# A graph layer's node stage in 49 steps of 1024 nodes in place of 98 of 512, with W1 as 64-row products

## The chip, the core and the metric

The kernel runs on one core of one Trainium2 chip. The core's engines are TensorE (PE, whose weight loads are listed as PEld), VectorE (DVE), ScalarE (ACT), GpSimd (POOL) and SyncE (SP); they have instruction streams of their own and wait for each other through semaphores. The metric is the device time of one execution in microseconds. The profile is one execution taken by the hardware profiler.

## What is computed

A graph layer over N = 50000 nodes with 64 features and 50000 edges, sorted by their target node: messages from edges, a softmax over the edges of a node, their weighted sum, then two linear layers with a layer norm between, a residual and a last layer norm.

```python
msg = jax.nn.relu(x[src] + edge_attr) + EPS
m = jax.ops.segment_max(msg, dst, num_segments=N)
e = jnp.exp(msg - m[dst])
denom = jax.ops.segment_sum(e, dst, num_segments=N)
agg = jax.ops.segment_sum(e / denom[dst] * msg, dst, num_segments=N)
out = agg + x
h = out @ W1.T + b1                                # W1: 128 x 64
h = jax.nn.relu(_layer_norm(h, g1, be1))           # over the 128 features of h
y = h @ W2.T + b2                                  # W2: 64 x 128
return _layernorm(x + y, axis=-1)                  # over 64 features
```

## The kernel before

The program has three parts. A preparation of some 35 us sorts out indices and constants. The edge stage works in 49 steps of 2 x 512 edges, of which POOL gathers x[src] with one indirect DMA per 128 edges; it writes one row per pair of nodes that has edges to `seg_rows` in DRAM. The node stage, which the change is about, starts when all these rows are stored.

Before, the node stage takes 98 steps of 512 nodes, four nodes to a partition. `pipeline` unrolls the steps in turns of eight; `slot.step(-k)` in an engine's `nodes` function means the step that started k steps ago, so the order in which such blocks stand in `nodes` is the engine's fixed order within a step. No scheduler moves anything. For each step:

- SP loads x into one of eight slots of `x_in` (L450); POOL gathers rows of `seg_rows` into one of four slots of `agg`, two indirect DMAs of 128 rows per step (L519).
- DVE adds the two into `o_sum` (L825). PE turns it with two 128x128 transposes (L982), and ACT copies the result to `o_t` (L1103). In `o_t` the 64 features of even nodes lie in partitions 0 to 63, those of odd nodes in 64 to 127.
- PE multiplies by W1 (L974), one product per half. Each uses all 128 rows: `w1_t` holds W1 in the 64 rows of its half and zeros in the other 64. W1 is centered beforehand, so that the mean over h is already taken off.
- ACT squares h + b1 (L1098); PE multiplies the squares by a matrix of 1/128 (L966), so that the variance stands in every partition; ACT takes Ln and then Exp with -0.5 (L1091, L1093); DVE scales h (L816); ACT applies g1, be1 and Relu (L1080).
- PE starts y with a product of three rows that adds b2 (L954, bf16) and multiplies by W2, four products of 64 columns (L958).
- DVE adds x to y into `z` (L829), sums (L832), centers (L834); ACT squares (L1085); DVE sums that (L841); ACT takes Ln and Exp of 128x4 values (L1108, L1111); DVE scales into `res` (L849); SP stores it (L458).

An fp32 product is shown in the profile as two MATMUL instructions, each with a weight load; here they are called its passes. A transpose is one. PSUM has eight banks of 512 fp32 values per partition; h has four slots of one bank each, `ot_ps` and `var_ps` one bank each, y two.

Some tiles of the node stage lie in buffers of the edge stage, and the profile shows them by the name of that buffer: `agg` as log_d, `x_in` as x_src, the squares as below, the inverse deviation as e_exp, the scaled h as e_msg, `z` and `res` as row_out.

Of the kernel before, what the change touches and what calls it, by code (L numbers as in the profile page):

```python
# [21 lines left out]
P = 128  # L22
C = 64
G = 4
GROUP = P * G
EPS = 1e-07
# [3 lines left out]
ALU = mybir.AluOpType  # L30
# [54 lines left out]
def gnn_resnorm(nc, x, src, dst, edge_attr, W1, b1, g1, be1, W2, b2, out):  # L85
# [8 lines left out]
    NB = -(-N // GROUP)  # L94
    NC = 2 * NB
# [4 lines left out]
    SUMS_MADE = 7  # L100
    BLOCKS_FOUND = 11
    PAIRS_FOUND = 12
    MERGED = 10
    RE = 4
# [3 lines left out]
    tail_nodes = (N - (NB - 1) * GROUP) // G  # L108
    assert (N - (NB - 1) * GROUP) % G == 0

# [3 lines left out]
    with ExitStack() as ctx:  # L114
# [45 lines left out]
        w1_t = sb("w1_t", [P, 2, P])  # L160
        w2_t = sb("w2_t", [P, C])
        b1_c = sb("b1_c", [P, 1])
        b2_row = sb("b2_row", [3, G, C])
        b2_rest = sb("b2_rest", [3, 2, G, C])
        b2_cut = sb("b2_cut", [3, 3, G, C], BF16)
        b2_sum = sb("b2_sum", [3, 2, G, C])
        b2_part = sb("b2_part", [3, G, C], BF16)
# [5 lines left out]
        x_src = sb("x_src", [P, RE, G, 2, C])  # L173
        attr = sb("attr", [P, RE, G, 2, C])
        same_bc = sb("same_bc", [P, RE, GROUP])
        state = sb("state", [P, 3, RE * GROUP + 1])
        below = sb("below", [P, 2, GROUP])
        e_exp = sb("e_exp", [P, 2, GROUP])
        e_msg = sb("e_msg", [P, 2, GROUP])
        log_d = sb("log_d", [P, 2, GROUP])  # L180
# [14 lines left out]

        codes = sb("codes", [P, NB, 2], I32)
        code_part = sb("code_part", [P, 2, NB, 2], I32)
        odd_has = sb("odd_has", [P, NB, 2])
        some = sb("some", [P, NB, 2])
        upto = sb("upto", [P, NB, 2])  # L200
# [3 lines left out]
        pair_row = sb("pair_row", [P, NB, 2], I32)  # L204
        agg = log_d[:, :, :].rearrange("p s n -> p (s n)").rearrange("p (r k c) -> p r k c", r=4, k=G)

        x_in = x_src[:, :, :, :, :].rearrange("p t k h c -> p (t k h c)").rearrange("p (r k c) -> p r k c", r=R, k=G)
        o_sum = sb("o_sum", [P, 2, G, C])
        o_t = sb("o_t", [P, 2, 2, P])
        sq = below[:, :, :].rearrange("p s (r n) -> p s r n", r=2)  # L210
        inv = e_exp[:, :, :].rearrange("p s (r n) -> p s r n", r=2)
        h_n = e_msg[:, :, :].rearrange("p s (r q n) -> p s r q n", r=2, q=2)
        rows_free = row_out[:, :, :, :, :, :].rearrange("p s k h w c -> p (s k h w c)").rearrange("p (a n k c) -> p a n k c", a=2, n=4, k=G)
        z = rows_free[:, 0]
        z_sq = sb("z_sq", [P, 2, G, C])
        z_sum = sb("z_sum", [P, 2, G])
        z_var = sb("z_var", [P, 2, G])
        z_log = sb("z_log", [P, 2, G])
        z_inv = sb("z_inv", [P, 2, G])
        res = rows_free[:, 1]  # L220
# [125 lines left out]
        def node_rows(table, j):  # L346

            return table[bass.ds(j * GROUP, GROUP), :].rearrange("(p k) c -> p k c", k=G)
# [21 lines left out]
        def _(sp):  # L370
# [70 lines left out]
            def nodes(slot):  # L441
                s = slot.step(0)
                if s:

                    wait(sp, z_made, s.j - R + 1)
                    if s.known and s.j == NB - 1:
                        sp.dma_start(x_in[0:tail_nodes, s.slot, :, :], x[s.j * GROUP:N, :].rearrange(
                            "(p k) c -> p k c", k=G)).then_inc(x_here[s.slot], 16)
                    else:
                        sp.dma_start(x_in[:, s.slot, :, :], node_rows(x, s.j)).then_inc(x_here[s.slot], 16)  # L450
                s = slot.step(-10)
                if s:
                    wait(sp, normed, s.j + 1)
                    if s.known and s.j == NB - 1:
                        sp.dma_start(out[s.j * GROUP:N, :].rearrange("(p k) c -> p k c", k=G),
# [4 lines left out]
            pipeline(sp, nodes, NB, R, 0, 10)  # L460
# [4 lines left out]
        def _(pool):  # L465
# [48 lines left out]
            for j in range(NB):  # L514
# [3 lines left out]
                for q in range(2):  # L518
# [6 lines left out]
        def _(dve):  # L525
# [62 lines left out]
            then(v.tensor_scalar(int_a[:, :, :], dst_i[:, :, :], 2, P - 1, ALU.arith_shift_right, ALU.bitwise_and))  # L588
            then(v.tensor_scalar(minus_p[:, :, :], int_a[:, :, :], -1.0, 0.125, ALU.mult, ALU.add))
            then(v.tensor_scalar(int_a[:, :, :], dst_i[:, :, :], 9, None, ALU.arith_shift_right))  # L590
            then(v.tensor_scalar(col_of[:, :, :], int_a[:, :, :], 2.0, None, ALU.mult))
            then(v.tensor_scalar(int_a[:, :, :], dst_i[:, :, :], 1, 1, ALU.arith_shift_right, ALU.bitwise_and))
# [7 lines left out]
            dve.wait_ge(weights_loaded, 16 * 12)  # L600
# [39 lines left out]
            then(v.tensor_copy(b2_cut[:, 0], b2_row[:, :, :]))  # L640
            then(v.tensor_tensor(b2_rest[:, 0], b2_row[:, :, :], b2_cut[:, 0], ALU.subtract))
# [5 lines left out]
            then(v.scalar_tensor_tensor(b2_part[:, :, :], b2_cut[:, 2], ident[0:3, 2:3], b2_sum[:, 1], ALU.mult, ALU.add))  # L647
# [5 lines left out]
            def count_up_to():  # L653
# [3 lines left out]
                v.tensor_scalar(codes[:, :, :], count_ps.rearrange("p (b q) -> p b q", q=2), 4.0, None,  # L657
# [482 lines left out]
```

## Time and profile before

| what | value |
|---|---|
| median of 3 runs | 907.42 us (906.49 to 907.52) |
| the profiled execution's own time | 906.51 us |
| its span, first to last instruction | 904.7 us |
| busy share of the span | PE 80%, DVE 83%, ACT 78%, POOL 62% |
| mean granted TensorE clock | 0.903 |
| edge stage, about | 35 to 527 us |
| node stage, about | 540 to 905 us |

A busy share is an average over stages with different limits: in the edge stage POOL issues gathers nearly all the time, in the node stage other engines are busiest. Recorded durations of neighbouring instructions on one engine overlap a little, so a step is best measured from start to start.

### The profile page before, as it was taken

Reading aid. Unit: us, or ns where it says so; the run is one execution under the profiler, and the core shown is the slowest. Engines: PE = TensorE matmul, PEld = TensorE weight load, DVE = VectorE, ACT = ScalarE, POOL = GpSimd, SP = SyncE. Lnnn points to the kernel's source line nnn. Section 1 sums busy time; section 2 is a strip of 40 time slices with the busy share of each in tenths; the row PEclk is TensorE's granted clock in tenths of the full one; section 3 lists DMA queues with packets and bytes.
Section 4 is the critical chain, followed back from the end, with each engine's and each line's share of the span. In section 5 each row is a group of like instructions: output and inputs, shape, how many; then the busy total and the mean of one; then the engine's idle time right before and its main releaser. Section 6 shows DMA issues by size and latency. Waiting matters only on the chain.

```text
span 904.7 us, 16114 instructions
## 1 busy us (share of the span) xinstructions
PE 727.8 (80%) x3602; PEld 497.0 (55%) x3602; DVE 753.2 (83%) x1597; ACT 709.1 (78%) x1570; POOL 564.9 (62%) x602
## 2 busy tenths in 40 slices
PE   1477787877788868887887518999999999999996
PEld 1345554554456545554654305666666666666664
DVE  5799999988888998898898814888888888888887
ACT  0587877778767786678677217999999999999997
POOL 7777777777777777777777017655555555555530
PEclk9999889888888888889889658999999999999998
DMA  6234444444444544444443132433333344344431
GB/s 110 51 85 119 110 110 117 96 104 123 96 96 98 123 101 96 99 117 107 96 94 97 48 96 72 118 111 113 107 112 111 108 112 113 108 111 112 109 92 46
DMA packets 157189, 91.44 MB, mean 101 GB/s; under 512 B 71338, under 2 KB 147748, under 8 KB 157156
## 3 DMA queue, kind: packets, MB, share of 16 engines
q1 hardware_dynamic: 131890, 64.54, 25.2%
q0 software_dynamic: 18880, 25.73, 14.4%
q10 hardware_dynamic: 6392, 0.90, 0.6%
q14 instruction: 20, 0.16, 0.1%
q8 instruction: 7, 0.11, 0.0%
HBM read 52.31 MB, written 38.79 MB: 101 GB/s over the span
## 4 chain that ended last, share of the span: by engine, by line
ACT 22%; issue 11%; DVE 7%; PE 5%; POOL 3%; DMA 2%; DVEq 0%; ACTq 0%; SPq 0%; POOLq 0%
ACT below L1098 7%; ACT e_msg L1080 6%; DVE row_out L849 4%; ACT z_sq L1085 4%; POOL x_src L496 3%; ACT o_t L1103 3%; ACT z_log L1108 2%; PE psum L966 2%; DMA seg_rows<-mrg,cut_at 1%; PE psum L914 1%; DVE state L737 1%; PE psum L974 1%; DVE z_var L841 1%; PE psum L916 0%; PE psum L958 0%
## 5 line engine op out<-in xcount | busy, mean ns | idle before, releaser
L496 POOL DMA_INDIRECT x_src<-in_x_dram,src_idx x368 | 348.9, 948 | 112.2 <-issue 108.3
L519 POOL DMA_INDIRECT log_d<-seg_rows,pair_row x196 | 186.8, 953 | 154.2 <-DVE o_sum L825 106.7
L1045 ACT ACTIVATE row_out<-psum,eps_col 128x1024 f32<-128x1024 f32 x49 | 54.6, 1115 | 112.4 <-PE psum L922 112.3
L1064 ACT ACTIVATE off_p<-node_ids,minus_p 128x128 bf16<-128x128 bf16 x392 | 119.0, 386 | 25.3 <-DVE mid_int L614 25.3
L914 PE MATMUL psum<-ident,attr 128*128 128x128 f32 x392 | 104.2, 358 | 21.4 <-DMA x_src<-in_x_dram,src_idx 21.4
L966 PE MATMUL psum<-below,mean_w 128*128 128x512 f32 x196 | 110.1, 644 | 11.0 <-ACT below L1098 4.7
L816 DVE SCALAR_TENSOR_TENSOR e_msg<-psum,b_c,e_exp 128x512 f32<-128x512 f32 x98 | 73.6, 751 | 49.9 <-ACT e_exp L1093 49.7
L958 PE MATMUL psum<-w_t,e_msg 128*128 128x64 f32 x784 | 109.1, 282 | 1.7 <-ACT e_msg L1080 1.7
L974 PEld LDWEIGHTS psum<-o_t,w_t 128*128 128x128 f32 x392 | 74.9, 191 | 52.5 <-issue 46.4
L958 PEld LDWEIGHTS psum<-w_t,e_msg 128*128 128x128 f32 x784 | 95.7, 192 | 13.5 <-ACT e_msg L1080 1.9
L974 PE MATMUL psum<-o_t,w_t 128*128 128x256 f32 x392 | 101.6, 382 | 0.5 <-ACT o_t L1103 0.5
L916 PE MATMUL psum<-ident,x_src 128*128 128x128 f32 x392 | 100.9, 350 | 0.0
L914 PEld LDWEIGHTS psum<-ident,attr 128*128 128x128 f32 x392 | 82.1, 259 | 29.9 <-issue 17.3
L705 DVE TENSOR_TENSOR_SCAN state<-same_bc,state,psum 128x512 f32<-128x512 f32 x49 | 62.6, 1278 | 39.6 <-PE psum L916 39.4
L902 PE MATMUL psum<-ident,quot 128*128 128x128 f32 x196 | 34.4, 301 | 67.0 <-DVE quot L748 67.0
L916 PEld LDWEIGHTS psum<-ident,x_src 128*128 128x128 f32 x392 | 83.7, 264 | 0.0
L1080 ACT ACTIVATE e_msg<-e_msg,vecs 128x512 f32<-128x512 f32 x98 | 78.5, 801 | 2.5 <-issue 2.1
L782 DVE TENSOR_SCALAR hot_c<-col_ids,dst_c 128x196 bf16<-128x196 bf16 x392 | 76.6, 286 | 1.0 <-issue 0.8
L902 PEld LDWEIGHTS psum<-ident,quot 128*128 128x128 f32 x196 | 21.7, 146 | 91.1 <-DVE quot L748 91.1
L1098 ACT ACTIVATE below<-psum,b_c 128x512 f32<-128x512 f32 x98 | 65.8, 671 | 2.2 <-PE psum L974 2.2
L1091 ACT ACTIVATE e_exp<-psum,eps_col 128x512 f32<-128x512 f32 x98 | 65.5, 668 | 1.4 <-PE psum L966 1.4
L768 DVE TENSOR_TENSOR_SCAN hold<-same_bc,hold,psum 128x512 f32<-128x512 f32 x48 | 61.4, 1279 | 4.4 <-DVE psum L755 1.7
(173 smaller groups left out, 1469.8 us busy)
## 6 DMA issues: line engine op xcount, KB each, us to landing
seg_rows<-row_out SPq DMA_DIRECT2D x98, 256.0 KB, 2.7
x_src<-in_x_dram SPq DMA_DIRECT2D x97, 128.0 KB, 2.0
out_dram<-row_out SPq DMA_DIRECT2D x97, 128.0 KB, 1.8
attr<-in_edge_attr_dram SPq DMA_DIRECT2D x91, 128.0 KB
x_src<-in_x_dram,src_idx POOLq DMA_INDIRECT x368
log_d<-seg_rows,pair_row POOLq DMA_INDIRECT x196
attr<-in_edge_attr_dram ACTq DMA_DIRECT2D x6, 128.0 KB
x_src<-in_x_dram,src_slot POOLq DMA_INDIRECT x24
```

Source lines behind the costliest of these rows:

```text
L496: nc.gpsimd.indirect_dma_start(out=x_src[:, slot, k, half, :], out_offset=None, in_=x, in_offset=bass.IndirectOffsetOnAxis(ap=which, axis= ...
L519: nc.gpsimd.indirect_dma_start(out=agg[:, j % 4, 2 * q:2 * q + 2, :].rearrange("p k c -> p (k c)"), out_offset=None, in_=seg_rows[0:NO_ROW ...
L782: ins = v.tensor_scalar(hot_c[:, h.slot % 2, 2 * k + half, :], col_ids[:, :], dst_c[:, bass.ds(h.j * G + k, 1), half], None, ALU.is_equal)
L816: v.scalar_tensor_tensor(h_n[:, s.slot % 2].rearrange("p r q n -> p r (q n)"), h_ps[:, s.slot % 4], b1_c[:, 0:1], inv[:, s.slot % 2], ALU. ...
L914: t.matmul(msg_ps[:, s.slot % 2, k * P:(k + 1) * P], attr[:, s.slot, k].rearrange("p h c -> p (h c)"), ident[:, :], start=True, stop=False)
L916: ins = t.matmul(msg_ps[:, s.slot % 2, k * P:(k + 1) * P], x_src[:, s.slot, k].rearrange("p h c -> p (h c)"), ident[:, :], start=False, st ...
L958: ins = t.matmul(y_ps[:, s.slot % 2, k * C:(k + 1) * C], h_n[:, s.slot % 2, k % 2, k // 2, :], w2_t[:, :], start=False, stop=(k == G - 1), ...
L966: t.matmul(var_ps, mean_w[:, :], sq[:, s.slot % 2].rearrange("p r n -> p (r n)"), start=True, stop=True).then_inc(var_made, 1)
L974: ins = t.matmul(h_ps[:, s.slot % 4, half, :], w1_t[:, half, :], o_t[:, s.slot % 2].rearrange("p q n -> p (q n)"), start=True, stop=True)
L1064: ins = a.activation(off_p[:, 2 * k + half, :], node_ids[:, :], ACT.Abs, bias=minus_p[:, bass.ds(h.j * G + k, 1), half])
L1080: a.activation(hv, hv, ACT.Relu, bias=vecs[:, 2:3], scale=vecs[:, 1:2]).then_inc(h_relu, 1)
L1098: a.activation(sq[:, s.slot % 2], h_ps[:, s.slot % 4], ACT.Square, bias=b1_c[:, 0:1]).then_inc(sq_made, 1)
```

## The change

- A step has 1024 nodes, eight to a partition (`K = 8`, `NODES = 1024`), and the stage 49 steps. Four gathers of 128 rows belong to a step (`PAIRS = 4`). The edge stage's count of edges per node is coded for the new order of nodes, in the same number of columns (196).
- ACT's and DVE's instructions of a step get twice the columns: 1024 where there were 512, 512 where there were 256, 128x8 where there were 128x4.
- W1 is held once per half without zeros. The two products of a step use 64 rows each, partitions 0 to 63 and 64 to 127, with 512 columns each, and write different PSUM banks. The mean product is done twice per step, once per half, the b2 product has 512 columns, there are four transposes and eight products with W2.
- h has two slots of two banks, the variance one slot of two banks, y one bank where there were two.
- The order of blocks changes on DVE, PE and ACT, and the pipeline is five steps deep on ACT and DVE in place of seven. DVE's `o_sum` belongs to the step after the current one and stands first.
- The node stage's tiles lie in larger buffers of the edge stage, so the names in the profile change: `agg` in quot, `o_sum`, `o_t`, the squares and the inverse deviation in state, the scaled h in same_bc, `x_in` in rows_in, `z` and its square in work, `res` in row_out.
- In the preparation, three small loads of b2 and a memset of `w1_t` go, and seven instructions that cut b2 into bf16 parts have 64 columns in place of 256. The prefix count gets one more small addition.

On PE, one whole step of the node stage near its end, before. Names are those of the buffers above; ident is the identity of a transpose, mean_w the matrix of 1/128, and x2, x4 are instructions in a row.

```order
L954 MATMUL psum<-b_part,ones_b 128x256
L958 MATMUL psum<-w_t,e_msg 128x64 x4
L966 MATMUL psum<-below,mean_w 128x512
L974 MATMUL psum<-o_t,w_t 128x256 x2
L982 MATMUL psum<-ident,o_sum 128x128 x2
```

The same place after the change:

```order
L962 MATMUL psum<-ident,state 128x128 x4
L968 MATMUL psum<-b_part,ones_b 128x512
L972 MATMUL psum<-w_t,same_bc 128x64 x8
L980 MATMUL psum<-state,mean_w 128x512 x2
L988 MATMUL psum<-state,w_t 128x512 x2
```

The transposes moved from the end of a step to its start, and the W1 product to its end, with as many W1 products for twice the nodes, each with twice the columns.

On DVE, one step of the node stage before (e_msg is the scaled h, row_out is z and res):

```order
L816 SCALAR_TENSOR_TENSOR e_msg<-psum,b_c,e_exp 128x512
L825 TENSOR_TENSOR o_sum<-log_d,x_src 128x256
L829 TENSOR_TENSOR row_out<-psum,x_src 128x256
L832 TENSOR_REDUCE z_sum<-row_out 128x4
L834 SCALAR_TENSOR_TENSOR row_out<-z_sum,row_out 128x256
L841 TENSOR_REDUCE z_var<-z_sq 128x4
L849 TENSOR_TENSOR row_out<-row_out,z_inv 128x256
```

And after (state<-quot,rows_in is the sum of gathered rows and x):

```order
L824 TENSOR_TENSOR state<-quot,rows_in 128x512
L830 SCALAR_TENSOR_TENSOR same_bc<-psum,b_c,state 128x1024
L836 TENSOR_REDUCE z_var<-work 128x8
L840 TENSOR_TENSOR work<-psum,rows_in 128x512
L843 TENSOR_REDUCE z_sum<-work 128x8
L845 SCALAR_TENSOR_TENSOR work<-z_sum,work 128x512
L855 TENSOR_TENSOR row_out<-work,z_inv 128x512
```

The sum moved ahead of the scaling and is that of the next step, and the second reduction moved ahead of the addition of x to y.

The core of the diff:

```diff
-    NB = -(-N // GROUP)
-    NC = 2 * NB
+    NB = -(-N // NODES)
+    NC = PAIRS * NB
...
-        w1_t = sb("w1_t", [P, 2, P])
+        w1_t = sb("w1_t", [P, P])
...
-        ot_ps = psum[:, 0, 0:2 * P]
-        h_ps = psum[:, 1:5, :].rearrange("p s (r n) -> p s r n", r=2)
-        var_ps = psum[:, 5, :]
-        y_ps = psum[:, 6:8, 0:G * C]
+        ot_ps = psum[:, 0, :]
+        h_ps = psum[:, 1:5, :].rearrange("p (s h) n -> p s h n", h=2)
+        var_ps = psum[:, 5:7, :]
+        y_ps = psum[:, 7, :]
...
-                for q in range(2):
+                for q in range(PAIRS):
                     nc.gpsimd.indirect_dma_start(
...
-            then(v.memset(w1_t[:, :, :], 0.0))
...
-                then(v.tensor_copy(w1_t[rows, half, :], w_ps[rows, 0:P]), last=False)
+                then(v.tensor_copy(w1_t[rows, :], w_ps[rows, 0:P]), last=False)
...
             def nodes(slot):
...
-                s = slot.step(0)
+                s = slot.step(1)
                 if s:
-                    dve.wait_ge(agg_here[s.slot], 32 * s.turn + 32)
+                    dve.wait_ge(agg_here[s.slot], 16 * PAIRS * s.turn + 16 * PAIRS)
                     dve.wait_ge(x_here[s.slot], 16 * s.turn + 16)
                     wait(dve, o_turned, s.j - 1)
                     v.tensor_tensor(o_sum[:, s.slot % 2], agg[:, s.slot % 4], x_in[:, s.slot], ALU.add).then_inc(o_summed, 1)
...
-            pipeline(dve, nodes, NB, R, 0, 6, back=6 + 4)
+            pipeline(dve, nodes, NB, R, 1, 4, back=4 + 4)
...
-                s = slot.step(-4)
+                s = slot.step(-3)
                 if s:
-                    wait(pe, z_made, s.j - 1)
-                    t.matmul(y_ps[:, s.slot % 2], ones_b[:, :], b2_part[:, :, :].rearrange("p k c -> p (k c)"),
+                    wait(pe, z_made, s.j)
+                    t.matmul(y_ps, ones_b[:, :], b2_part[:, :].rearrange("p (a c) -> p a c", a=1).broadcast_to((3, K, C)),
                              start=True, stop=False, skip_group_check=True)
...
-                    t.matmul(var_ps, mean_w[:, :], sq[:, s.slot % 2].rearrange("p r n -> p (r n)"),
-                             start=True, stop=True).then_inc(var_made, 1)
+                    for half in range(2):
+                        ins = t.matmul(var_ps[:, half, :], mean_w[:, :], sq[:, s.slot % 2, half, :], start=True, stop=True)
+                    ins.then_inc(var_made, 1)
...
-                    wait(pe, h_scaled, s.j - 3)
+                    wait(pe, h_scaled, s.j - 1)
                     for half in range(2):
-                        ins = t.matmul(h_ps[:, s.slot % 4, half, :], w1_t[:, half, :],
-                                       o_t[:, s.slot % 2].rearrange("p q n -> p (q n)"), start=True, stop=True)
+                        ins = t.matmul(h_ps[:, s.slot % 2, half, :], w1_t[half * C:half * C + C, :],
+                                       o_t[half * C:half * C + C, s.slot % 2, :], start=True, stop=True)
                     ins.then_inc(h_made, 1)
...
-            pipeline(act, nodes, NB, R, 0, 6)
+            pipeline(act, nodes, NB, R, 0, 4)
```

ACT's order within a step becomes: Square of h (step i-1), copy of the turned sum (i), Square of z (i-4), Relu (i-2), the two small ones for z (i-4), Ln and Exp of the variance (i-1).

## Rows read from the trace of the kernel before

**Rows 1.** Busy us (and instructions) per engine, clock, DMA share, GB/s, by stretch

```profile
544.00:549.00 5.00, 3.24 (x9) 2.00 (x9) 0.85 (x2) 1.20 (x3) 3.78 (x5) 0.55 0.20 52
...
600.00:890.00 290.00, 281.37 (x1386) 195.22 (x1386) 242.84 (x572) 282.95 (x654) 147.40 (x155) 1.00 0.39 107
```

**Rows 2.** Timeline of ACT, one step: start, duration, line, tiles, shape

```profile
700.86 0.80 ACT L1080 ACTIVATE e_msg<-e_msg,vecs 128x512 f32<-128x512 f32 x1
701.56 0.40 ACT L1085 ACTIVATE z_sq<-row_out 128x256 f32<-128x256 f32 x1
701.87 0.67 ACT L1091 ACTIVATE e_exp<-psum,eps_col 128x512 f32<-128x512 f32 x1
702.57 0.63 ACT L1093 ACTIVATE e_exp<-e_exp 128x512 f32<-128x512 f32 x1
703.11 0.67 ACT L1098 ACTIVATE below<-psum,b_c 128x512 f32<-128x512 f32 x1
703.67 0.38 ACT L1103 ACTIVATE o_t<-psum 128x256 f32<-128x256 f32 x1
...
704.38 0.80 ACT L1080 ACTIVATE e_msg<-e_msg,vecs 128x512 f32<-128x512 f32 x1
```

**Rows 3.** Timeline of PE, one step early in the stage (passes in a row merged)

```profile
557.65 1.10 PE L958 MATMUL psum<-w_t,e_msg 128*128 128x64 f32 x8
558.60 1.08 PE L966 MATMUL psum<-below,mean_w 128*128 128x512 f32 x2
559.51 1.03 PE L974 MATMUL psum<-o_t,w_t 128*128 128x256 f32 x4
560.37 0.38 PE L982 MATMUL psum<-ident,o_sum 128*128 128x128 f32 x2
560.69 0.28 PE L954 MATMUL psum<-b_part,ones_b 3*128 3x256 bf16 x1
560.89 1.10 PE L958 MATMUL psum<-w_t,e_msg 128*128 128x64 f32 x8
```

**Rows 4.** Chain of waits that ended last: start, us, what

```profile
541.79 2.55 DMA log_d<-seg_rows,pair_row
...
546.07 2.09 PE psum L974 x4
...
654.02 1.14 PE psum L966 x2
...
682.47 1.14 PE psum L966 x2
```

**Rows 5.** Timeline of DVE, its last instruction

```profile
902.17 0.42 DVE L849 TENSOR_TENSOR row_out<-row_out,z_inv 128x256 f32<-128x256 f32 x1 [0.27 <-ACT z_inv L1111]
```

**Rows 6.** The page's groups: busy us, mean ns | idle before, releaser

```profile
L496 POOL DMA_INDIRECT x_src<-in_x_dram,src_idx x368 | 348.9, 948 | 112.2 <-issue 108.3
...
L1045 ACT ACTIVATE row_out<-psum,eps_col 128x1024 f32<-128x1024 f32 x49 | 54.6, 1115 | 112.4 <-PE psum L922 112.3
```

**Rows 7.** Timeline of PE in the edge stage, 6-row and 128-row products

```profile
302.86 0.39 PE L929 MATMUL psum<-masks,pick 6*128 x1
303.18 0.43 PE L936 MATMUL psum<-hot_c,hot_p 128*128 128x196 bf16 x3
...
304.76 1.02 PE L886 MATMUL psum<-state,minus_ident 128*128 128x512 f32 x2
305.71 0.39 PE L888 MATMUL psum<-masks,pick 6*128 x1
```

**Rows 8.** DVE's instructions by line and shape: busy us, mean ns

```profile
L748 DVE TENSOR_TENSOR quot<-state,psum 128x512 f32<-128x512 f32 x49 | 32.4, 662 | 0.0
...
L633 DVE MEMSET w_t<- 128x256 f32 x1 | 0.3, 272 | 0.1
```

**Rows 9.** Timeline of POOL, gathers at the node stage's start

```profile
543.05 0.95 POOL L519 DMA_INDIRECT log_d<-seg_rows,pair_row  x1 [0.30 <-issue]
544.31 0.95 POOL L519 DMA_INDIRECT log_d<-seg_rows,pair_row  x1 [0.31 <-issue]
```

More of the change, by code:

```diff
@@ L25 @@
 GROUP = P * G
+K = 8
+NODES = P * K
+PAIRS = K // 2
 EPS = 1e-07
@@ L172, in gnn_resnorm @@
         src_slot = sb("src_slot", [P, EARLY, G, 2], I32)
-        x_src = sb("x_src", [P, RE, G, 2, C])
-        attr = sb("attr", [P, RE, G, 2, C])
+        rows_in = sb("rows_in", [P, 2, RE, G, 2, C])
+        x_src = rows_in[:, 0]
+        attr = rows_in[:, 1]
         same_bc = sb("same_bc", [P, RE, GROUP])
         state = sb("state", [P, 3, RE * GROUP + 1])
[L177 to L180, printed above, removed]
+        work = sb("work", [P, 4, 2, GROUP])
+        below = work[:, 0]
+        e_exp = work[:, 1]
+        e_msg = work[:, 2]
+        log_d = work[:, 3]
         quot = sb("quot", [P, RE * GROUP + 1])
@@ L458, in nodes @@
                         sp.dma_start(node_rows(out, s.j), res[:, s.slot % 4, :, :]).then_inc(out_stored[s.slot], 16)
[L460 removed]
+            pipeline(sp, nodes, NB, R, 0, 9)
             for i in range(R):
@@ L810, in nodes @@
             def nodes(slot):
-                s = slot.step(-3)
+                s = slot.step(1)
+                if s:
+                    dve.wait_ge(agg_here[s.slot], 16 * PAIRS * s.turn + 16 * PAIRS)
+                    dve.wait_ge(x_here[s.slot], 16 * s.turn + 16)
+                    wait(dve, o_turned, s.j - 1)
+                    v.tensor_tensor(o_sum[:, s.slot % 2], agg[:, s.slot % 4], x_in[:, s.slot], ALU.add).then_inc(o_summed, 1)
+                s = slot.step(-2)
                 if s:
@@ L980, in nodes @@
                     wait(pe, o_copied, s.j)
-                    for q in range(2):
+                    for q in range(PAIRS):
                         ins = t.transpose(ot_ps[:, q * P:(q + 1) * P],
@@ L1075, in nodes @@
             def nodes(slot):
-                s = slot.step(-3)
+                s = slot.step(-1)
                 if s:
-                    act.wait_ge(h_scaled, s.j + 1)
-                    hv = h_n[:, s.slot % 2].rearrange("p r q n -> p (r q n)")
-                    a.activation(hv, hv, ACT.Relu, bias=vecs[:, 2:3], scale=vecs[:, 1:2]).then_inc(h_relu, 1)
-                s = slot.step(-5)
+                    act.wait_ge(h_made, s.j + 1)
+                    wait(act, var_made, s.j - 1)
+                    a.activation(sq[:, s.slot % 2], h_ps[:, s.slot % 2], ACT.Square, bias=b1_c[:, 0:1]).then_inc(sq_made, 1)
+                s = slot.step(0)
+                if s:
+                    act.wait_ge(o_turned, s.j + 1)
+                    wait(act, h_made, s.j - 1)
+                    a.activation(o_t[:, s.slot % 2], ot_ps, ACT.Copy).then_inc(o_copied, 1)
+                s = slot.step(-4)
                 if s:
@@ L1111, in nodes @@
                     a.activation(z_inv[:, s.slot % 2, :], z_log[:, s.slot % 2, :], ACT.Exp, scale=-0.5).then_inc(zinv_made, 1)
-            pipeline(act, nodes, NB, R, 0, 6)
+                s = slot.step(-1)
+                if s:
+                    act.wait_ge(var_made, s.j + 1)
+                    wait(act, h_scaled, s.j - 1)
+                    iv = inv[:, s.slot % 2]
+                    a.activation(iv, var_ps, ACT.Ln, bias=eps_col[:, 1:2]).then_inc(hlog_made, 1)
+                    act.wait_ge(hlog_made, s.j + 1)
+                    a.activation(iv, iv, ACT.Exp, scale=-0.5).then_inc(hinv_made, 1)
+            pipeline(act, nodes, NB, R, 0, 4)
 _INS = ['x', 'src', 'dst', 'edge_attr_64', 'L0_gnn_W1', 'L0_gnn_b1', 'L0_gnn_g1', 'L0_gnn_be1', 'L0_gnn_W2', 'L0_gnn_b2']
```

192 lines of the change are left out of this document (88 added, 104 removed).

## The prediction

> **What bounds the kernel now.** I began with the busy times of the node stage alone, because the change leaves the edge stage's steps as they are. From 600 to 890 us PE is busy 281.4 of 290 us, ACT 283.0, DVE 242.8 and POOL 147.4, at a granted clock of 1.00 [rows 1]. PE and ACT both look full, so the next view was one step in order of time. ACT's eight instructions return after 704.38 − 700.86 = 3.52 us, each starting about 0.1 us before its predecessor's recorded end, or 0.03 behind it where it needs its result (the second Exp) [rows 2]. So ACT is full without a wait. The same view for PE over a stretch soon after the stage's start, when ACT did not yet have its last operations to do, shows PE returning after 560.89 − 557.65 = 3.24 us [rows 3]. So ACT paces the stage at 3.52 us per 512 nodes, and PE would need 3.24. In the chain of waits the same product stands 28.45 us apart eight steps on (682.47 − 654.02), 3.557 per step: the turn of the eight-step loop costs 0.3 us beside 8 × 3.52 [rows 4]. The stage's first gathered rows land at 541.79 + 2.55 = 544.34 [rows 4] and VectorE's last instruction ends at 902.59 [rows 5]: 358.25 us, of which 98 × 3.557 = 348.6 are steps and 9.65 are filling and draining.
>
> **The steps of 1024 nodes.** All of it is a question of what one step of twice the size costs on each engine, against 2 × 3.52 = 7.04 (2 × 3.557 = 7.11 with the turns).
>
> ACT: same eight instructions, four growing from 512 to 1024 columns, two from 256 to 512, two tiny ones staying. A 512-column Square takes 0.67 [rows 2] and a 1024-column ACTIVATE out of PSUM 1.115 [rows 6]: 0.445 per 512 columns, with the fixed part paid once. From 256 columns (0.38) to 512 (0.67) the difference is 0.29, but that mixes in another function; I take 0.43 per 512 and 0.215 per 256. The step becomes 3.52 + 4 × 0.43 + 2 × 0.215 = 5.67. What the change saves on ACT is the fixed part of eight instructions, 1.37 us per 1024 nodes.
>
> PE, from starts in [rows 3]. Transposes: two with the change to the 3-row product take 0.32, each further one 0.11 (two end 0.38 after the first starts, one lasts 0.27), so four take 0.54. The b2 product of 512 columns: in the edge stage a 6-row product of 512 columns holds PE 303.18 − 302.86 = 0.32 until the 128-row product behind it starts [rows 7]. W2: eight passes take 558.60 − 557.65 = 0.95, of which about 0.05 opens the group; sixteen take 1.83 to 1.90, I take 1.83. The mean product: two passes of 512 columns take 0.91, four 1.77 to 1.82, I take 1.77. W1: before, four passes of 256 columns took 0.86, so 1.72 per 1024 nodes; after, there are four passes of 512 columns with 64 rows each.
>
> A change of the number of rows has a price that rows do show: the 6-row product behind two 128-row passes starts 305.71 − 304.76 = 0.95 after the first of them, where two passes of 512 columns take 0.86, as four of 256 do (560.37 − 559.51) [rows 3, 7]: 0.10 for one change. The change adds two per step (into the 64-row products and out): 0.20. Here a rule speaks against the change and can be weighed. The Trainium skill, TensorEngine Tiling (Array Packing), section Key Properties, says that a change of the tiling mode drains TensorE; the 0.10 of rows 7 agrees with it, and the sum is the same with the rule as with the row. The same section says that different tiles can load weights and multiply in parallel, while rows 3 show every pass waiting for the one before; by the rule with passes in order the sum is that with 1.29, by the rows' spacing carried over it is that with 1.72.
>
> PE's step: 0.54 + 0.32 + 1.83 + 1.77 + 1.29 + 0.20 = 5.95 (6.38 with nothing hidden, 5.52 with half).
>
> DVE: 242.8 busy in 290 us is 2.98 per step [rows 1]. 256 columns take 0.42 [rows 5], 512 take 0.66 [rows 8], so 0.25 per 256 columns. The seven instructions grow by 8 × 256 columns in all (two for the scaling, one for each of six): 2.98 + 2.0 = 5.0. POOL: gathers start 544.31 − 543.05 = 1.26 apart, four make 5.0 [rows 9]. Both fit into 5.95 without setting it.
>
> So PE becomes the bound at **5.95 per step**, ACT close behind at 5.67.
>
> **The moved sum.** VectorE's sum for step i+1 now stands ahead of the scaling of i−2. Before, the transposes stood last in PE's step and show no idle time ahead of them [rows 3], so an earlier sum had nothing to give; now they stand first, a step earlier in PE's order, and the moved sum only keeps them from waiting. Queued behind it is the whole DVE step, should rows be late: POOL runs up to three steps ahead and needs 5.0 of each 5.95, so I cost it at nothing; if that cover went, the price is what the gathers exceed the step by. One y bank instead of two makes the b2 product of a step wait for the sum z of the step before, which VectorE does in the step between; its own work of 5.0 leaves about 1 us for that, so nothing. x loads and stores are half as many of twice the size, issued four or more steps ahead on SP: nothing.
>
> **Ahead of the stage.** The memset of `w1_t` (0.27 [rows 8]) and 192 of 256 columns in seven b2 instructions (0.2 each) go: 1.7 us of preparation at most. I take 0: POOL's 368 gathers of the edge stage have idle time ahead of them from their own issue alone (108.3 of 112.2 [rows 6]), and they do not wait for these. One more small addition in the prefix count: below 0.3, taken as 0.
>
> **Sum.** The first step waits for four gathers instead of two: + 2 × 1.26 = 2.5. Steps: 49 × 5.95 = 291.6. Loop turns: 49 / 8 × 0.3 = 1.8. Filling and draining: the chain of a single step through all engines, of operations that at most double; I take 2 × 9.65 = 19.3 (the end below is about 15). Together 315.2 against 358.25, so 43.0 less. The profiled execution took 906.51 for a span of 904.7, 0.1% below the median of 907.42; 906.51 − 43.0 = 863.5, and with half of the difference to the median **864 us**.
>
> **Rivals.**
> 1. *The 64-row halves follow each other.* Step 6.38, 49 × 6.38 = 312.6, total 336.2, so 22 less: 884.5. For it: every pass in rows 3 and 7 starts when the one before has been streamed. Against it: none of these pairs had different rows. The stage must stay under (358.25 − 2.5 − 1.8 − 19.3) / 49 = 6.83 per step to gain at all.
> 2. *More is hidden than one pass of four.* PE needs 5.52, ACT's 5.67 sets the step: 277.8 + 23.6 = 301.4, so 57 less: 850.
> 3. *The clock falls (slower than before).* PE at the lower level, 1.2 GHz, takes twice as long: four passes of W1 ended after 2.09 us at 546.07, where they end after 1.03 at 1.00 [rows 3, 4], and the mean clock from 544 to 549 was 0.55 [rows 1]. A step would take about 11.9, 5.95 more; 43 / 5.95 = 7 of the 49 steps at the lower level eat the whole gain. If half the stage ran so, the time would be 863.5 + 146 = 1010. Against it: PE keeps work in all of a step if it is the bound, and the clock stood at 1.00 over 290 us in which PE was busy 97% [rows 1].
> 4. *The change brings nothing measurable*: step 6.8, by waits between PE and ACT that each cost 0.4 or more. For it: both engines are within 5% of each other, and var, h and y now have one or two buffers. Against it: between the Square that a mean product waits for and the Ln that waits for that product, ACT now has the copy, the z Square, the Relu and the two small ones, about 2.6 us by rows 2 with the growth, against 1.8 for the product.
>
> **Chances.** Forecast (one pass of four hidden, 858 to 870) 0.52; rival 1 0.28; rival 2 0.10; rival 3 0.05; rival 4 0.05, of which a fifth within 0.2%. 0.2% (1.8 us) is about what a measurement of this kernel can tell from no change. Faster 0.93, same 0.01, slower 0.06. The range holds the forecast, rival 1 and most of rival 2: 849 to 887.
>
> **What would show it.** The changed profile should show: the node stage's step at 5.9 to 6.0 us in the chain of waits; ACT busy about 95% with a wait of some 0.3 us per step, most likely ahead of its first Square for the W1 product; PE without waits beyond 0.1; in PE's order of time the first pass of the second half of W1 starting within 0.05 us of the second pass of the first half, and the whole group taking 1.3 between its first start and the next transposes; about 0.1 ahead of it and behind it; four passes of the mean product 1.8; ACT's 1024-column instructions at 1.06 to 1.23; the edge stage ending at the same time within 1 us. The forecast is wrong if W1's passes stand 0.43 apart (rival 1), if the clock row of the stage is below 1.00 (rival 3), if ACT's or DVE's instructions grow by more than the columns, or if filling and draining take far from 19 us.

## The result and the profile after

The changed kernel took 854.13 us (median of 4 runs, 853.32 to 855.13) against 906.95 for the kernel before beside it (4 runs, 905.34 to 907.52): a ratio of 0.942, interval 0.940 to 0.944, so 53 us less. The forecast was 864, range 849 to 887. The profiled execution took 854.2 for a span of 852.4.

Busy time by stretch (per engine, then granted clock, DMA share and GB/s), answering to [rows 1]:

```profile
544.00:600.00 56.00, 44.98 (x201) 24.42 (x202) 30.50 (x41) 38.90 (x51) 42.53 (x45) 0.87 0.34 96
600.00:820.00 220.00, 220.00 (x1130) 127.46 (x1129) 197.02 (x273) 217.53 (x312) 149.14 (x150) 1.00 0.49 135
```

PE is busy in all of 220 us, ACT in 217.5, at full clock: two engines without a gap. In the same stretch the list of waits has none for PE or ACT on another engine; VectorE's only one is for ACT, 0.53 us in each of 39 steps:

```profile
PEld psum L988 <- issue: 29.5, 39, 0.8
DVE z_var L836 <- ACT work L1095: 20.5, 39, 0.6
```

One step of PE in order of time (start, busy, line, tiles; passes in a row merged), answering to [rows 3]:

```profile
700.69 1.94 PE L980 MATMUL psum<-state,mean_w 128*128 128x512 f32 x4
702.56 1.13 PE L988 MATMUL psum<-state,w_t 64*128 64x512 f32 x4
703.62 0.66 PE L962 MATMUL psum<-ident,state 128*128 128x128 f32 x4
704.21 0.39 PE L968 MATMUL psum<-b_part,ones_b 3*128 3x512 bf16 x1
704.52 2.00 PE L972 MATMUL psum<-w_t,same_bc 128*128 128x64 f32 x16
706.36 0.65 PE L980 MATMUL psum<-state,mean_w 128*128 128x512 f32 x1
```

Read from start to start: mean 1.87, W1 1.06, transposes 0.59, b2 0.31, W2 1.84, together 5.67 us. The W1 group is the row to look at. Its four passes stream 512 columns each, which takes 0.43 per pass where they follow each other, and yet the next transpose starts 1.06 after the first of them. A view that ends at 702.9, 0.34 after the group's start, shows why: two passes have already begun, where passes 0.43 apart would show one.

```profile
702.56 0.70 PE L988 MATMUL psum<-state,w_t 64*128 64x512 f32 x2
```

ACT over the same step, answering to [rows 2]: every instruction starts before or right behind its predecessor's recorded end, and the Square returns after 704.89 − 699.23 = 5.66.

```profile
699.23 1.10 ACT L1085 ACTIVATE state<-psum,b_c 128x1024 f32<-128x1024 f32 x1
700.23 0.59 ACT L1090 ACTIVATE state<-psum 128x512 f32<-128x512 f32 x1
...
701.22 1.24 ACT L1100 ACTIVATE same_bc<-same_bc,vecs 128x1024 f32<-128x1024 f32 x1
...
704.89 1.10 ACT L1085 ACTIVATE state<-psum,b_c 128x1024 f32<-128x1024 f32 x1
```

The chain of waits (start, us, what) gives the way into the stage and the length of the steps, answering to [rows 4]:

```profile
528.11 3.12 DMA seg_rows<-row_out
...
532.72 9.00 DMA seg_rows<-mrg,cut_at
...
542.59 0.97 POOL quot L523
...
585.57 1.93 PE psum L972 x16
...
591.24 1.93 PE psum L972 x16
...
823.60 1.93 PE psum L972 x16
```

From 585.57 to 823.60 lie 42 steps: 5.667 each, as between single neighbours (591.24 − 585.57 = 5.67), so the turn of the loop costs nothing.

The stage's first and last instructions of VectorE, answering to [rows 5]:

```profile
548.91 0.69 DVE L824 TENSOR_TENSOR state<-quot,rows_in 128x512 f32<-128x512 f32 x1 [21.84 <-DMA quot<-seg_rows,pair_row]
...
844.67 0.69 DVE L855 TENSOR_TENSOR row_out<-work,z_inv 128x512 f32<-128x512 f32 x1 [0.61 <-ACT z_inv L1108]
```

The kernel before has these two pieces in its chain, and this first gather in POOL's timeline, which the rows ahead of the prediction did not show:

```profile
532.64 7.00 DMA seg_rows<-mrg,cut_at
...
544.37 0.44 DVE o_sum L825
```

```profile
540.51 0.98 POOL L519 DMA_INDIRECT log_d<-seg_rows,pair_row  x1 [6.96 <-DMA seg_rows<-mrg,cut_at]
```

Now the change of the span, 904.7 to 852.4, can be laid out. The edge stage's last rows start to be stored at 528.11 in both. The scatter of the merged rows takes 9.00 instead of 7.00, and the first gather starts 2.08 later (542.59 against 540.51). From there to the first sum: 6.32 instead of 3.86, + 2.46. From the first sum to VectorE's end: 845.37 − 548.91 = 296.46 instead of 902.60 − 544.37 = 358.23, so − 61.8. From there to the end of the span: 7.06 instead of 2.1, + 4.95. The sum is − 52.3. The steps gave more than forecast, and 7 us were lost at the two ends of the stage.

### The profile page after: what moved, and what is told of

Read it like the earlier page. It is cut to its first block, busy times and chain, and to the rows that moved or that the text cites. A ratio compares the mean times of both kernels' runs of the same rounds, so it can differ in the third digit from the quotient of the medians.

```text
span 852.4 us, 13576 instructions
## 1 busy us (share of the span) xinstructions
PE 671.7 (79%) x3357; PEld 426.0 (50%) x3357; DVE 707.7 (83%) x1254; ACT 643.4 (75%) x1178; POOL 569.7 (67%) x602
## 4 chain that ended last, share of the span: by engine, by line
PE 38%; POOL 35%; issue 14%; DVE 6%; DMA 5%; ACT 1%; SPq 1%; DVEq 0%; POOLq 0%; ACTq 0%
POOL rows_in L500 33%; PE psum L972 11%; PE psum L980 10%; PE psum L988 6%; PE psum L962 3%; PE psum L920 3%; DMA rows_in<-in_x_dram,src_idx 3%; PE psum L922 3%; PE psum L968 2%; POOL quot L523 2%; DMA seg_rows<-mrg,cut_at 1%; DMA raw<-in_src_dram 1%; DVE state L743 1%; DVE hold L774 0%; DMA seg_rows<-row_out 0%
## 5 line engine op out<-in xcount | busy, mean ns | idle before, releaser
L500 POOL DMA_INDIRECT rows_in<-in_x_dram,src_idx x368 | 348.0, 946 | 112.2 <-issue 108.2
L523 POOL DMA_INDIRECT quot<-seg_rows,pair_row x196 | 192.8, 984 | 75.3 <-issue 66.4
L920 PE MATMUL psum<-ident,rows_in 128*128 128x128 f32 x392 | 106.2, 365 | 17.2 <-DMA rows_in<-in_x_dram,src_idx 17.0
L922 PE MATMUL psum<-ident,rows_in 128*128 128x128 f32 x392 | 102.9, 357 | 0.0
L972 PE MATMUL psum<-w_t,same_bc 128*128 128x64 f32 x784 | 98.7, 280 | 0.0
L980 PE MATMUL psum<-state,mean_w 128*128 128x512 f32 x196 | 96.7, 616 | 2.0 <-ACT state L1085 2.0
L972 PEld LDWEIGHTS psum<-w_t,same_bc 128*128 128x128 f32 x784 | 92.0, 193 | 11.1 <-issue 10.9
L920 PEld LDWEIGHTS psum<-ident,rows_in 128*128 128x128 f32 x392 | 84.0, 265 | 25.7 <-issue 16.0
L922 PEld LDWEIGHTS psum<-ident,rows_in 128*128 128x128 f32 x392 | 85.8, 270 | 0.0
L824 DVE TENSOR_TENSOR state<-quot,rows_in 128x512 f32<-128x512 f32 x49 | 33.7, 688 | 39.6 <-DMA quot<-seg_rows,pair_row 39.6
L1100 ACT ACTIVATE same_bc<-same_bc,vecs 128x1024 f32<-128x1024 f32 x49 | 60.5, 1235 | 4.8 <-DVE same_bc L830 4.8
L830 DVE SCALAR_TENSOR_TENSOR same_bc<-psum,b_c,state 128x1024 f32<-128x1024 f32 x49 | 62.7, 1279 | 1.1 <-ACT state L1116 1.1
L726 DVE TENSOR_TENSOR_SCAN state<-psum,state,work 128x512 f32<-128x512 f32 x48 | 61.1, 1273 | 0.0
L743 DVE TENSOR_TENSOR_SCAN state<-psum,state,work 128x512 f32<-128x512 f32 x48 | 61.1, 1273 | 0.0
```

The costliest lines, as they stand in the source:

```text
L500: nc.gpsimd.indirect_dma_start(out=x_src[:, slot, k, half, :], out_offset=None, in_=x, in_offset=bass.IndirectOffsetOnAxis(ap=which, axis= ...
L523: nc.gpsimd.indirect_dma_start(out=agg[:, j % 4, 2 * q:2 * q + 2, :].rearrange("p k c -> p (k c)"), out_offset=None, in_=seg_rows[0:NO_ROW ...
L743: v.tensor_tensor_scan(state[:, 2, now(r.slot)], c_ps[:, r.slot % 2, :], e_msg[:, r.slot % 2, :], 0.0 if first else state[:, 2, end_of(r.s ...
L830: v.scalar_tensor_tensor(h_n[:, s.slot % 2], h_ps[:, s.slot % 2], b1_c[:, 0:1], inv[:, s.slot % 2], ALU.add, ALU.mult).then_inc(h_scaled, 1)
L920: t.matmul(msg_ps[:, s.slot % 2, k * P:(k + 1) * P], attr[:, s.slot, k].rearrange("p h c -> p (h c)"), ident[:, :], start=True, stop=False)
L922: ins = t.matmul(msg_ps[:, s.slot % 2, k * P:(k + 1) * P], x_src[:, s.slot, k].rearrange("p h c -> p (h c)"), ident[:, :], start=False, st ...
```

## Experiments

The theory after the comparison: the two 64-row halves of W1 run wholly beside each other because they use different rows of the array; PE's step so falls to ACT's, and both set the pace. Its rivals: the halves are as serial as before and the gain is the larger step's, or one engine alone paces. The kernel before took 904.07 us beside e1 to e4, 906.65 beside e5 to e8, and 905.43 beside e9 to e11 and e0, which is the changed kernel once more. Kernels given without an interval were timed once.

**e1: W1 with 128 rows again, steps of 1024 kept.**

```diff
-        w1_t = sb("w1_t", [P, P])
+        w1_t = sb("w1_t", [P, 2, P])
...
+            then(v.memset(w1_t[:, :, :], 0.0))
...
-                        ins = t.matmul(h_ps[:, s.slot % 2, half, :], w1_t[half * C:half * C + C, :],
-                                       o_t[half * C:half * C + C, s.slot % 2, :], start=True, stop=True)
+                        ins = t.matmul(h_ps[:, s.slot % 2, half, :], w1_t[:, half, :],
+                                       o_t[:, s.slot % 2, :], start=True, stop=True)
```

> W1 back to two products over all 128 rows with zeros in the other half, everything else of the change kept. Theory (the two 64-row halves run beside each other, and PE paces the step): the W1 group takes four passes of 0.43 = 1.72 us in place of 1.06 with its change of rows, one change of rows ahead of it (0.09) goes; the step rises from 5.67 to 6.2 us and the time from 854 to about 880 us. Rival (ACT paces the step, PE has room): the step stays at 5.67 and the time within 2 us of 854.

Measured: 877.64 us (876.98 to 879.14), ratio 0.971 (0.969 to 0.973). PE in order of time:

```profile
699.37 1.94 PE L981 MATMUL psum<-state,mean_w 128*128 128x512 f32 x4
701.15 1.88 PE L989 MATMUL psum<-state,w_t 128*128 128x512 f32 x4
702.86 0.60 PE L963 MATMUL psum<-ident,state 128*128 128x128 f32 x4
...
705.54 1.51 PE L981 MATMUL psum<-state,mean_w 128*128 128x512 f32 x3
```

W1 takes 1.71, the mean 1.78 and the step 6.17, which is the prediction's sum with its upper end for W1 and without changes of rows (6.38 − 0.20 = 6.18). Beside it the kernel before took 904.07 and e3 below, which has the time of the changed kernel, 853.68. So the change without the 64 rows brings 26.4 us, and the 64 rows on top of it 24.0.

**e2: both halves read the same 64 rows.** The odd nodes' h is computed from the even nodes' sums here.

```diff
-                        ins = t.matmul(h_ps[:, s.slot % 2, half, :], w1_t[half * C:half * C + C, :],
-                                       o_t[half * C:half * C + C, s.slot % 2, :], start=True, stop=True)
+                        ins = t.matmul(h_ps[:, s.slot % 2, half, :], w1_t[0:C, :],
+                                       o_t[0:C, s.slot % 2, :], start=True, stop=True)
```

> Both 64-row products read partitions 0 to 63 (weights and turned sum), so the odd nodes' part of h is computed from the even nodes and the output is not the reference's; same number of passes, columns and banks. Theory (overlap needs different rows of the array): four passes one behind the other, starts 0.43 apart, the group takes 1.7 to 1.9 us, the step 6.3 to 6.4, the time about 886 us. Rival (a product of 64 rows streams faster by itself): pairs of passes still start together, the step stays 5.67, the time 854.

Measured: 892.81 us, where 886 was expected.

```profile
699.59 1.94 PE L980 MATMUL psum<-state,mean_w 128*128 128x512 f32 x4
701.45 1.98 PE L988 MATMUL psum<-state,w_t 64*128 64x512 f32 x4
703.36 0.66 PE L962 MATMUL psum<-ident,state 128*128 128x128 f32 x4
...
706.10 1.08 PE L980 MATMUL psum<-state,mean_w 128*128 128x512 f32 x2
```

Nothing but the rows differs, and the group takes 1.91 instead of 1.06: 0.85 more, two passes of 0.43. The step grows by as much, to 6.51 (706.10 − 699.59). With the 64 rows in one place the group is slower than the zero-padded one (1.71), by the 0.20 that go with the changes of rows. This is the decisive run: what overlaps is set by the rows that the halves use. The two halves write different PSUM banks in both kernels; what they would do in one bank was not tried.

The Trainium skill, TensorEngine Tiling (Array Packing), section Key Properties, which the prediction weighed, says that different tiles load weights and multiply in parallel; 1.06 against 1.91 agrees with it, for both passes of an fp32 product.

**e3 and e4: the moved sum.** In e3 the sum for the next step stands behind the scaling instead of first; in e4 it stands first but is that of the current step.

```diff
-                s = slot.step(1)
+                s = slot.step(0)
...
-            pipeline(dve, nodes, NB, R, 1, 4, back=4 + 4)
+            pipeline(dve, nodes, NB, R, 0, 4, back=4 + 4)
```

(The edit of e4; that of e3 moves the block of `slot.step(1)` behind the one of `slot.step(-2)` and nothing else.)

> VectorE's sum stands behind the scaling of h again, but still belongs to the next step. Theory (what matters is that the sum is a step ahead): the sum ends about 2 us before the transposes that need it, step 5.67, 854 us within 2. Rival (first place matters): PE's transposes wait for it, at least 0.3 us per step, 869 us or more.

> VectorE's sum stands first but belongs to the current step again, as before the change. Theory: transposes (0.6) and b2 and W2 products (0.3 and 2.0), then on VectorE the addition of x, its sum and its centering and the last scaling (0.72, 0.72, 0.65, 0.6), then the sum (0.7) come one behind the other, 6.3 to 6.4 per step, about 886 us, with PE waiting for the sum ahead of its transposes. Rival (the step ahead only saves a short wait that PE's slack covers): within 2 us of 854.

Measured: e3 853.68 us, ratio 0.945 (0.943 to 0.946), the same as the changed kernel. e4 919.31 us, slower than the kernel before, where 886 was expected. PE in e4, two places of its order of time, and the mean over the stage:

```profile
676.28 1.94 PE L980 MATMUL psum<-state,mean_w 128*128 128x512 f32 x4
...
680.15 0.66 PE L962 MATMUL psum<-ident,state 128*128 128x128 f32 x4 [0.87 <-DVE state L824]
...
709.03 3.36 PE L980 MATMUL psum<-state,mean_w 128*128 128x512 f32 x4
```

```profile
600.00:850.00 250.00, 224.56 (x1023) 126.29 (x1019) 181.01 (x246) 201.86 (x283) 140.03 (x143) 0.90 0.38 111
```

So the place within the step is worth nothing, the step ahead everything. Without it PE waits 0.6 to 0.96 for the sum ahead of its transposes in most steps. Where this is all, in 16 of the 38 steps between 589 and 860 us, a step takes 6.3 to 6.7, 6.5 on the mean. The others take 6.9 to 8.6, and there the clock is granted at its lower level in places (four mean passes in 3.36 instead of 1.94; 0.90 on the mean of 250 us, where the changed kernel has 1.00 from 600 to 820). 0.8 per step would be some 40 us of the 65; the rest goes with the lower clock and was not separated. The expectation missed that part.

**e5: the 64-row products in the kernel before**, with steps of 512; the halves of h lie in different banks, so a W1 product waits for the scaling two steps back in place of four.

```diff
...
-        h_ps = psum[:, 1:5, :].rearrange("p s (r n) -> p s r n", r=2)
+        h_ps = psum[:, 1:5, :].rearrange("p (b h) (c n) -> p c b h n", h=2, c=2)
...
-                    wait(pe, h_scaled, s.j - 3)
+                    wait(pe, h_scaled, s.j - 1)
                     for half in range(2):
-                        ins = t.matmul(h_ps[:, s.slot % 4, half, :], w1_t[:, half, :],
-                                       o_t[:, s.slot % 2].rearrange("p q n -> p (q n)"), start=True, stop=True)
+                        ins = t.matmul(h_ps[:, s.slot // 2 % 2, s.slot % 2, half, :], w1_t[half * C:half * C + C, :],
+                                       o_t[half * C:half * C + C, s.slot % 2].rearrange("p q n -> p (q n)"), start=True, stop=True)
```

> The kernel before, with 512 nodes per step, and W1 alone as 64-row products; the halves of h lie in different banks, and a W1 product waits for the scaling of h two steps back in place of four. Theory: the W1 group falls from 0.86 to about 0.65 per step on PE, but ACT paces that kernel at 3.52 per 512 nodes, so within 3 us of the kernel before. Rival (PE paced it): 98 times 0.2 = 20 us less.

Measured: 907.28 us, ratio 1.001 (1.000 to 1.003): nothing. The stretch from 600 to 820:

```profile
600.00:820.00 220.00, 208.64 (x1052) 114.90 (x1053) 184.10 (x435) 214.59 (x497) 117.77 (x124) 1.00 0.40 111
```

PE has a little less to do (208.6, against 281.37 × 220 / 290 = 213.5 before), ACT as much as before, and the time is ACT's. One W1 group of PE, with the transposes behind it:

```profile
704.21 0.70 PE L973 MATMUL psum<-o_t,w_t 64*128 64x256 f32 x4
704.84 0.44 PE L981 MATMUL psum<-ident,o_sum 128*128 128x128 f32 x2
```

The group takes 0.63 instead of 0.86, but the mean product ahead of it takes 0.10 longer than before and the transposes 0.05, so PE gains only 0.08 per step. Even these 98 × 0.08 = 8 us do not show in the time, which confirms what the prediction read from [rows 2]: ACT paces the kernel before. So the 64 rows bring nothing there; they bring 24 us once the larger step has taken ACT's fixed costs away and doubled the columns over which two passes overlap.

**e6, e7, e8: which engine sets the step now?** e6 leaves out the Relu of half the columns (ACT), e7 leaves out the b2 product (PE), e8 both; a single run each.

```diff
-                    hv = h_n[:, s.slot % 2].rearrange("p h n -> p (h n)")
+                    hv = h_n[:, s.slot % 2, 0]
...
-                    t.matmul(y_ps, ones_b[:, :], b2_part[:, :].rearrange("p (a c) -> p a c", a=1).broadcast_to((3, K, C)),
-                             start=True, stop=False, skip_group_check=True)
...
-                                       w2_t[:, :], start=False, stop=(k == K - 1), skip_group_check=True)
+                                       w2_t[:, :], start=(k == 0), stop=(k == K - 1), skip_group_check=True)
```

> The changed kernel with ACT's Relu over 512 of its 1024 columns only; the odd nodes' h goes on without gain, offset and Relu, so the output is not the reference's. ACT's step falls by 0.43 to 5.24. If PE paces the step at 5.67: within 2 us of 854. If ACT alone paces it: 49 times 0.43 = 21 less, 833.

> The changed kernel without the product of three rows that adds b2 to y, so the output lacks b2. PE's step falls by about 0.4 (0.32 of the product and 0.1 of a change of rows) to 5.26. If PE alone paces the step: about 834 us. If ACT needs the same 5.67: within 2 us of 854, and PE shows the 0.4 as waits.

> Both of the last two: ACT's Relu over half the columns and no b2 product; the output lacks both. If PE and ACT each need 5.67, this alone falls by about 0.4 per step, to about 834 us. If only one of them paced the step, it is no faster than the faster of the last two.

Measured: 856.78, 853.1 and 843.79 us. The chains of e6, e7 and e8, in this order, each from one step to the next:

```profile
701.03 1.93 PE psum L972 x16
...
706.70 1.93 PE psum L972 x16
```

```profile
700.64 1.24 ACT same_bc L1098
...
706.30 1.24 ACT same_bc L1098
```

```profile
703.47 1.33 POOL quot L523
...
708.86 1.34 POOL quot L523
```

With less on ACT the chain runs through PE at 5.67; with less on PE it runs through ACT at 5.66; with less on both, POOL's four gathers take over at 5.39. So two engines set the step, and a third stands 0.27 behind them. That is why e8 brought 10 us and not the 20 expected; 49 × 0.27 would be 13 us, and why it is 3 less was not followed. The prediction had POOL at 5.0, four gathers 1.25 apart. In e8 the second gather of a step takes over 1.2 in 39 of 49 steps, where the others take 0.95. The trace shows what runs beside it:

```profile
698.07 1.34 POOL L523 DMA_INDIRECT quot<-seg_rows,pair_row  x1 [0.31 <-issue]
...
698.51 0.68 DVE L855 TENSOR_TENSOR row_out<-work,z_inv 128x512 f32<-128x512 f32 x1
...
699.11 0.68 DVE L824 TENSOR_TENSOR state<-quot,rows_in 128x512 f32<-128x512 f32 x1
```

The gather ends at 699.41, 0.30 after VectorE went from L855 to L824. From 600 to 800 us, 37 of the 38 gathers of more than 1 us end 0.2 to 0.3 behind L855 in this way. In the changed kernel, where the gathers fall elsewhere in the step, all 22 such gathers do so behind L824 (19) or L855 (3). These are VectorE's two TENSOR_TENSOR that read no PSUM. So they seem to hold a gather up; no run moved or changed them to test it.

**e9, e10, e11: the two ends.** e9 stores the last 106 rows of 2 KB (one row per partition) in two transfers, of 96 and 10. e10 holds the third and later loads of x until the gathered rows of the first step have landed. e11 does both. e0 is the changed kernel in the same comparison.

```diff
+                    if s.known and s.j == 2:
+                        sp.wait_ge(agg_here[0], 16 * PAIRS)
...
-                        sp.dma_start(out[s.j * NODES:N, :].rearrange("(p k) c -> p k c", k=K),
-                                     res[0:tail_nodes, s.slot % 4, :, :]).then_inc(out_stored[s.slot], 16)
+                        for p0, p1 in ((0, 96), (96, tail_nodes)):
+                            sp.dma_start(out[s.j * NODES + p0 * K:s.j * NODES + p1 * K, :].rearrange("(p k) c -> p k c", k=K),
+                                         res[p0:p1, s.slot % 4, :, :]).then_inc(out_stored[s.slot], 16)
...
```

> The changed kernel once more, timed beside the next three on the same chip: 854 us, ratio to the kernel before 0.942 (0.940 to 0.944). What the next three take off is read from this run.

> Only the last store is changed: its 106 rows of 2 KB leave as two transfers, 96 and 10 rows. Theory: the 7.06 us between the last instruction of VectorE and the end of the span come from the one transfer of 106 rows, whose data kept 0.12 of the 16 engines busy, that is about two of them; 96 is a multiple of 16, so this part spreads, and the end comes 2 to 3 us after the last instruction, as the 2.1 us of before: about 4.5 us less, 849.5 us. Rival: the end is a fixed latency of a store that comes alone, or both parts again use two engines: no change, 854 us.

> Only the issue of the loads of x is changed: the first two blocks are loaded as before, the third waits until the gathered rows of the first step have landed, so that 0.5 MB and not 2 MB lies in the queues when the merged rows are scattered. Theory: the scatter of 9.00 us (7.00 in the kernel before, whose first eight loads of x are 1 MB) is longer by the packets of x ahead of it; it falls to 5 to 7 us, and the time by 2 to 3.5 us, to 851 us. Rival: the scatter's time is its own, or the first sums then wait for x: no change or some us more, 854 to 857 us.

> The last two edits together. If both theories hold, the gains add, since one lies ahead of the steps and the other behind them: about 7 us less than the changed kernel, 847 us. If neither does, 854 us.

| kernel | us, median of 5 | ratio to the kernel before |
|---|---|---|
| e0 | 854.30 | 0.943 (0.942 to 0.945) |
| e9 | 849.90 | 0.940 (0.938 to 0.942) |
| e10 | 852.74 | 0.942 (0.940 to 0.943) |
| e11 | 848.62 | 0.937 (0.936 to 0.938) |

The last store: a stretch of 1 us of it in the changed kernel, and one in e9. The two columns before the GB/s at the end are clock and DMA share:

```profile
847.00:848.00 1.00, 0.00 (x0) 0.00 (x0) 0.00 (x0) 0.00 (x0) 0.00 (x0) 0.50 0.11 29
```

```profile
846.00:847.00 1.00, 0.00 (x0) 0.00 (x0) 0.00 (x0) 0.00 (x0) 0.00 (x0) 0.50 0.74 211
```

One transfer of 106 rows keeps 0.11 to 0.14 of the 16 engines busy, about two of them; with 96 and 10 rows it is 0.74, and from VectorE's end (845.26) to the end of the span (848.0) pass 2.7 us instead of 7.06. The gain of 4.4 us is the expected one, and the rival of a fixed latency has fallen.

The Trainium skill, DMA: Bandwidth & Descriptors, section "Why a DMA increments its semaphore by 16 and not by 1", says that a transfer uses the largest number of engines up to 16 that divides the outer dimension of both its sides. For 106 that gives 2, for 96 it gives 16; the two shares above agree with it.

The chain of e10 at the stage's start:

```profile
532.81 6.65 DMA seg_rows<-mrg,cut_at
...
549.12 4.55 DMA quot<-seg_rows,pair_row
```

The scatter falls from 9.00 (8.67 in e0) to 6.65, so the loads of x ahead of it were what made it longer. But the loads now start while the second step's rows are gathered, and these land after 4.55 instead of some 2.5. 1.6 us remain of the 2 to 3.5 expected, at the edge of what is told apart here. In e11 the two gains add up (5.7 against 4.4 + 1.6, where 7 was expected), and it is the fastest kernel that leaves nothing out.

## Why the prediction was right, and which steps missed

The direction, the order of size and most terms held; four steps missed, and partly cancel. The time lies outside the 858 to 870 of the prediction's own case and nearer to rival 2's 850. That it came within 10 us of the forecast is in part luck: the 7 us lost at the two ends hide as much of the miss in the steps.

**Held.** ACT's step: 5.67 forecast, 5.66 measured. ACT as the bound before: e5. PE's other terms: W2 1.83 and 1.84, mean 1.77 and 1.78 (e1), b2 0.32 and 0.31, transposes 0.54 and 0.53 (e1). The price of the change into 64-row products, 0.10: the mean product, 1.78 in e1, takes 1.87 when 64-row products follow. VectorE's 5.0: 197.02 busy in 220 us is 5.07 per step. First gathers + 2.5: + 2.46. Filling and draining 19.3: 296.46 − 49 × 5.667 = 18.8. Preparation 0: the edge stage ends at the same time.

**The term of W1 was mis-sized, and it was the large miss.** The prediction reasoned that passes are issued in order, that a second pass needs the rows of the first, and that so only the middle two of four can overlap: 1.29, and 0.20 for two changes of rows, 1.49. The trace shows two passes starting together, then the other two: 1.06 until the next transposes, and 0.09 ahead of it in the mean product, 1.15. Since passes on the same rows follow each other in e2, the two that start together must belong to different halves; how the queue comes by that order no run shows. The changes of rows cost more than the 0.20 forecast: 0.09 ahead of the group, 0.20 beyond its two passes of 0.43, and 0.05 in the transposes behind it. PE's step is 5.67 and not 5.95, 13.9 us over 49 steps. This is rival 2's mechanism, to which the prediction gave 1 in 10. Its numbers were not quite right either: it had PE at 5.52 and ACT alone as the bound, and its 850 lacks the two ends and has the loop turns in it. Rival 1, serial halves, is what e2 shows: 6.51 per step, where the rival had 6.38.

**PE as the bound, with ACT waiting 0.3 per step,** went with that term: neither waits, and e6 and e7 show that neither alone can be made to pay.

**Loop turns, 1.8 us,** are not there. The 0.3 of a turn stood in the kernel before in a stage that ACT paced. In e7 ACT paces the larger step, and a turn costs nothing there either: of eight steps one takes 5.73, the next 5.59, the others 5.66. So it is not ACT's pace alone that makes a turn cost; what does in the smaller step stays open.

**x loads and stores "half as many of twice the size: nothing"** missed twice. Eight loads of 256 KB instead of 128 lie ahead of the scatter (+ 2.08), and the last store's 84 partitions became 106 (+ 4.95). Both were countable beforehand: in the kernel before SP issues the eight loads from 528.66 to 532.80, up to the start of the scatter at 532.64, and `tail_nodes` follows from N and the step.

From the forecast's 863.5: − 13.9 for W1 and its neighbours, − 1.8 turns, − 0.5 filling, + 2.1 scatter, + 4.95 store is 854.3; the profiled execution took 854.2.

**The moved sum** was costed at nothing because the cover was there, and e3 agrees for its place. But the price named for losing the cover, late gathers, was the wrong one: e4 shows that a sum of the current step lengthens the step by some 0.8 with PE waiting for it, and that the clock then is lower in part of the stage. That is rival 3's mechanism; the changed kernel, where PE does not wait, stays at 1.00 from 600 to 820.

## What to carry to other kernels

Two fp32 products of 64 rows that use different halves of the array and different PSUM banks cost here about one and the changes of rows; two that use the same half cost two and the changes of rows. With 256 columns the changes of rows ate most of the overlap (e5). Before one engine's step is shortened, list what the others need for it: here ACT had to give first, then PE paid, and 0.27 us further stands POOL. When a tile size changes, look at the remainder and at the queue ahead of the next dependent transfer: both ends together cost 7 us of a gain of 60.

## What was not expected of the hardware

The two halves' passes overlap although every fp32 product is two passes: the group takes 1.06 us, of which two passes are 0.86 and 0.20 goes with the changes of rows. A store of 106 partitions ran on about two of 16 engines (share 0.11 to 0.14, 27 to 53 GB/s), 96 and 10 on most of them (0.74, 211 GB/s). And a wait of 0.6 to 0.96 us per step in a PE that is otherwise full went together with a mean granted clock of 0.90 over 250 us. One of POOL's gathers took 1.33 us and more in most steps of e8 instead of 0.95, and ended 0.2 to 0.3 us behind one instruction of VectorE; with it four gathers needed 5.39 and not 5.0.
